# Spectral layer with half-step angles, paired channels and a block-diagonal spectrum set up on chip

**Profile.** One profiled execution on the slowest core, in us unless ns is written; L12 is line 12 of the kernel. 1 busy time (PEld: TensorE's weight loads), 2 busy tenths in 40 slices (PEclk: granted clock), 3 DMA queues, 4 the chain that ended last, 5 costly groups with the idle time before them and its releaser, 6 DMA issues. The chain is left out here.

```text
span 4256.9 us, 72092 instructions
## 1 busy us (share of the span) xinstructions
PE 3840.7 (90%) x21336; PEld 3118.8 (73%) x21336; DVE 3024.6 (71%) x5199; ACT 1545.4 (36%) x2605; POOL 2069.1 (49%) x1164
## 2 busy tenths in 40 slices
PE   0199999999999999999888989999877999999995
PEld 0178888888888888888588979999876666677662
DVE  4499999999999999999755456566556555565451
ACT  0043333333333333333133035455004444344441
POOL 0078898888888988898600000000002433234432
PEclk9999999999999999999999999999988999999997
DMA  9633333333333333333382742323642666655656
GB/s 217 134 77 93 95 95 92 91 94 95 96 91 94 95 94 93 92 93 95 77 267 91 134 117 90 100 61 80 114 100 76 154 143 158 151 137 151 148 122 161
DMA packets 598397, 485.36 MB, mean 114 GB/s; under 512 B 103504, under 2 KB 515472, under 8 KB 593936
## 3 DMA queue, kind: packets, MB, share of 16 engines
q1 hardware_dynamic: 595280, 480.24, 45.9%
q10 hardware_dynamic: 2944, 2.70, 0.3%
HBM read 265.75 MB, written 71.30 MB: 79 GB/s over the span
## 5 line engine op out<-in xcount | busy, mean ns | idle before, releaser
L415 POOL TENSOR_TENSOR c_pr<-c_pr 128x1024 f32<-128x1024 f32 x384 | 960.2, 2501 | 31.0 <-DVE c_pr L586 11.4
L586 DVE SCALAR_TENSOR_TENSOR c_pr<-c_p,b3p,c_x0o 128x512 f32<-128x512 f32 x640 | 475.2, 744 | 82.4 <-PE c_p L544 73.8
L595 DVE SCALAR_TENSOR_TENSOR c_py<-c_x0o,c_w,c_py 128x512 f32<-128x512 f32 x640 | 476.2, 744 | 23.8 <-ACT c_py L461 23.5
L1618 POOL TENSOR_TENSOR s_x<-s_x,s_ob 128x512 f32<-128x512 f32 x128 | 195.6, 1555 | 597.8 <-DMA s_ob<-s_ow 597.8
L544 PE MATMUL c_p<-c_yh,w_hi 128*128 128x512 f32 x1152 | 457.0, 397 | 7.6 <-DVE c_pr L586 6.4
L1670 PE MATMUL s_pc<-s_gw,s_b 128*128 128x512 f32 x960 | 424.0, 596 | 38.6 <-DMA s_gw<-s_g 20.6
L544 PE MATMUL c_p<-c_yl,w_hi 128*128 128x512 f32 x1152 | 455.6, 395 | 0.0
L544 PE MATMUL c_p<-c_yh,w_lo 128*128 128x512 f32 x1152 | 454.6, 395 | 0.0
L1670 PEld LDWEIGHTS s_pc<-s_gw,s_b 128*128 128x128 f32 x960 | 179.9, 190 | 260.6 <-issue 237.5
L441 POOL TENSOR_TENSOR c_xl<-c_x,c_xh 128x650 fp32r<-128x650 f32 x128 | 219.2, 1712 | 270.6 <-ACT c_xh L494 270.4
L470 ACT ACTIVATE c_th<-c_to 128x650 fp32r (+1 forms) x128 | 95.9, 749 | 646.7 <-PE c_pf L513 564.8
(11 more groups left out here) (218 smaller groups left out, 8695.4 us busy)
## 6 DMA issues: line engine op xcount, KB each, us to landing
s_gw<-s_g SPq DMA_DIRECT2D x160, 272.0 KB, 6.0
c_x<-in_x_rows_dram SPq DMA_DIRECT2D x256, 160.0 KB, 3.3
c_x0o<-c_x0e SPq DMA_DIRECT2D x256, 130.0 KB, 2.4
st_x<-in_x_dram SPq DMA_DIRECT2D x64, 512.0 KB, 15.7
c_to<-c_te SPq DMA_DIRECT2D x256, 128.0 KB, 2.5
c_xr<-in_x_dram SPq DMA_DIRECT2D x256, 128.0 KB, 2.9
x<-c_out SPq DMA_DIRECT2D x256, 128.0 KB, 2.5
a_x<-x SPq DMA_DIRECT2D x64, 512.0 KB, 7.9
```

The lines of the kernel that those rows point to most:

```text
L415: pool.tensor_tensor(PR[:, 2 * k:2 * k + 2, :], PR[:, 2 * k - 2:2 * k, :], PR[:, 2 * k:2 * k + 2, :], ALU.add).then_inc(add_done, 1)
L586: dve.scalar_tensor_tensor(rows(PR[:, k, :] if k < 8 else PL[:, m.s, :]), rows(p3[k % 3][:, :]), t.b3p[:, bass.ds(m.b, 1), k], shifted(m, ...
L595: dve.scalar_tensor_tensor(y, shifted(d, k), w1[:, k:k + 1], y, ALU.mult, ALU.add)\
L1618: ins = pool.tensor_tensor(x, x, OB[:, g % 2, :, c:c + CT, :].rearrange("p f c j -> p c j f"), ALU.add)
```

**Starting point.**

| what | value |
|---|---|
| time, median of 3 runs | 4262.9 us (4259.37 to 4268.18) |
| profiled execution, its own time | 4258.77 us |
| span in the trace | 4256.9 us, mean granted TensorE clock 0.974 |
| PE, PE weight load, DVE, ACT, POOL busy over the span | 90%, 73%, 71%, 36%, 49% |
| window 2080 to 2560 us (nearly all of a_, start of r_) | PE 415.76, DVE 247.45, ACT 134.44, POOL 34.31 us busy |
| window 2560 to 3060 us (nearly all the rest of r_) | PE 474.11, DVE 303.23, ACT 226.01, POOL 0.00 us busy |

**Computes.**

```python
def dht_2d(x):
    f = jnp.fft.fftn(x, axes=(2, 3))
    ff = jnp.fft.fftn(x[:, :, ::-1, ::-1], axes=(2, 3))
    return (f.real - ff.imag).astype(x.dtype)

def idht_2d(X):
    return dht_2d(X) / (X.shape[2] * X.shape[3])

def spectral_pass(x_ht, w, size1, size2):
    conv = jnp.einsum('bixy,ioxy->boxy', x_ht[:, :, :32, :32], w)
    return jnp.pad(conv, ...)

x_ht = dht_2d(x)
out_ht = spectral_pass(x_ht, weights1, size1, size2)
x_reconstructed = idht_2d(out_ht)
mask = (jnp.abs(x - x_reconstructed) > 0.1).astype(x.dtype)
x_refine_ht = dht_2d(x * mask)
out_ht = out_ht + spectral_pass(x_refine_ht, refine_weights1, size1, size2)
return idht_2d(out_ht)          # layer: x = x + this, on group-normed x
```

**Patch.** The transforms use angles moved by half a step, so that each is two products of a basis in place of four, times a factor: per mode (in spread, ahead of the mixing) for the forward one, per pixel (place) for the inverse. The row basis has 64 columns in place of 128, a forward tile holds 8 channels, and T is half as large. The inverse works on pairs of channels, c and c + 32, in the two halves of the partitions, with 64-row products and two banks of results; r_ has 8 tiles per sample, rings of 2 in place of 4, one bank for the forward rows in place of two. The spectrum is loaded compact and set into the block diagonal by ScalarE, with the channel ahead of the mode in memory. The difference moves from VectorE to GpSimd; VectorE multiplies by the factor there. The mixing has a weight and a result buffer per chunk, and the bases are constants of the program. In the core of the diff:

```diff
-def forward_rows(pe, psum, x, basis, q):
-
-    for c in range(CT):
-        last = pe.matmul(psum[:, c * P:(c + 1) * P], x[:, CT * q + c, :], basis[:, :], start=True, stop=True)
+def half_step_tables():
...
+    tau = 2 * np.pi / H
+    n, k = np.meshgrid(np.arange(H), np.arange(F), indexing="ij")
+    fwd = tau / 2 * ((2 * n + 1) * k % (2 * H))
+    inv = (tau / 2 * (n * (2 * k + 1) % (2 * H))).T
+    freq = tau / 2 * np.add.outer(np.arange(F), np.arange(F))
+    place = tau / 2 * np.add.outer(np.arange(H), np.arange(W))
+    factor = (np.cos(freq) - np.sin(freq)).reshape(2, 1, MODES)
+    ones = np.zeros((2, 1, MODES))
+    ones[0, 0, 0] = H * W
...
+        "fwd_rows": np.concatenate([np.cos(fwd), np.sin(fwd)], 1),
+        "fwd_cols": np.stack([np.cos(fwd) - np.sin(fwd), -np.cos(fwd) - np.sin(fwd)], 1),
+        "mode_factor": np.repeat(factor, C, 1).reshape(P, MODES),
+        "mode_ones": np.repeat(ones, C, 1).reshape(P, MODES),
+        "inv_cols": np.concatenate([inv_cols, inv_cols], 0),
+        "inv_rows": np.concatenate([inv_rows, inv_rows], 0),
+        "place_factor": np.cos(place) - np.sin(place),
...
+FT = 8
+TILES_F = C // FT
+HALF_C = C // 2
+
+
+def forward_rows(pe, psum, x, basis, channels):
+
+    for n, c in enumerate(channels):
+        last = pe.matmul(psum[:, n * 2 * F:(n + 1) * 2 * F], x[:, c, :], basis[:, :], start=True, stop=True)
     return last
 
 
 def forward_columns(pe, psum, T, basis, pairs=range(F // 2)):
 
     for u1 in pairs:
-        for k in range(4):
+        for k in range(2):
             for half in range(2):
                 last = pe.matmul(psum[C * half:C * half + C, u1 * F:(u1 + 1) * F], T[:, k * F + F // 2 * half + u1, :],
-                                 basis[:, k, :], start=(k == 0), stop=(k == 3))
+                                 basis[:, k, :], start=(k == 0), stop=(k == 1))
     return last
-
-
-def tile_of_T(T, psum, q):
-
-    return (T[:, :, CT * q:CT * q + CT],
-            psum[:, :].rearrange("p (c k) -> p k c", c=CT))
...
     def spread(self, dve, H, q):
         s = q % 2
         if q >= 2:
             dve.wait_ge(self.pe_done, 16 * (q - 1))
+        modes = slice(q * self.QM, (q + 1) * self.QM)
         for half in range(2):
-            last = dve.tensor_copy(
-                self.hd[C * half:C * half + C, s, :, B * half:B * half + B],
-                H[C * half:C * half + C, :, q * self.QM:(q + 1) * self.QM].rearrange("p b m -> p m b"))
+            part = slice(C * half, C * half + C)
+            last = dve.tensor_tensor(
+                self.hd[part, s, :, B * half:B * half + B],
+                H[part, :, modes].rearrange("p b m -> p m b"),
+                self.factor[part, modes].unsqueeze(2).to_broadcast([C, self.QM, B]), mybir.AluOpType.mult)
         last.then_inc(self.hd_done, 1)
...
-        NT = TILES_C
-        GROUP = 4
-        SUMS_AT, STD_AT = 11, 13
+        def as_weights(tile):
+            return tile.rearrange("p a b -> p (a b)").rearrange("p (o m) -> p o m", o=C)
+
+        def as_result(tile):
+            return tile.rearrange("p a b -> p (a b)")
+
+        mix = Mixing(sem, "a_mix", HD, factor,
+                     [WT[0], WT[1], TT[:, :, :, :].rearrange("p s k c -> p (s k c)").rearrange("p (o m) -> p o m", o=C),
+                      as_weights(X[:, 1, :, :])],
+                     [as_result(X[0:2 * B, 0, :, :]), as_result(WT[0][0:2 * B, :, :]), as_result(WT[1][0:2 * B, :, :]),
+                      TT[0:2 * B, :, :, :].rearrange("p s k c -> p (s k c)")], pT)
+        NT = TILES_F
+        GROUP = 2
+        SUMS_AT, STD_AT = 6, 6
+        BASES = half_step_bases(nc, "a", ("fwd_rows", "fwd_cols", "mode_ones", "mode_factor"))
...
+def inverse_pairs(pe, psum, O, basis, t):
+
+    for n in range(CT):
+        last = pe.matmul(psum[:, n * W:(n + 1) * W], O[:, CT * t + n, :], basis[:, :], start=True, stop=True)
+    return last
+
+
+def inverse_row_halves(pe, psum, ZH, ZL, basis):
+
+    for n, (k, z) in enumerate(((0, ZH), (0, ZL), (1, ZH))):
+        for half in range(2):
+            part = slice(C * half, C * half + C)
+            last = pe.matmul(psum[:, 512 * half:512 * half + 512], basis[part, k, :], z[part, :],
+                             start=(n == 0), stop=(n == 2))
+    return last
+
+
+DIAGONAL = [(C * half_c + F * k, half_c) for half_c in range(2) for k in range(2)]
+
+
+def load_spectrum(sp, S, o_ht, b, sem):
+
+    src = o_ht.rearrange("(h b) (u v) o -> b h v u o", h=2, v=F)
+    for at, half_c in DIAGONAL:
+        for half in range(2):
+            sp.dma_start(S[at:at + F, F // 2 * half:F // 2 * half + F // 2, :],
+                         src[b, half, :, :, HALF_C * half_c:HALF_C * half_c + HALF_C]).then_inc(sem, 16)
+
+
+def set_diagonal(eng, O, S, part):
+
+    at, _ = DIAGONAL[part]
+    return eng.activation(O[at:at + F, :, at:at + F].rearrange("p c u -> p u c"), S[at:at + F, :, :],
+                          mybir.ActivationFunctionType.Copy)
...
+        INV, ABS, MASK, FWD, TO_T = 1, 2, 3, 3, 4
...
+                for q in range(NT if here else ABS):
                     if here:
                         act.wait_ge(icols_done, NT * b + (q + 1))
-                        wait(act, irows_done, NT * b + (q + 1 - ZRING))
-                        act.activation(ZH[:, q % ZRING, :], pZ[q % 2][:, :], ACT.Copy).then_inc(zh_out, 1)
-                        if q % 8 == 0:
-                            act.wait_ge(x_in[s][q // 8], 64 * (b // 2) + 64)
-                        for g in (2 * q, 2 * q + 1):
+                        wait(act, irows_done, NT * b + (q + 1 - RING))
+                        act.activation(ZH[:, q % RING, :], pZ[q % 2][:, :], ACT.Copy).then_inc(zh_out, 1)
+                        if q % 4 == 0:
+                            act.wait_ge(x_in[s][q // 4], 64 * (b // 2) + 64)
+                        for g in (2 * q, 2 * q + 1, G // 2 + 2 * q, G // 2 + 2 * q + 1):
                             last = act.activation(X[:, s, 2 * g:2 * g + 2, :], X[:, s, 2 * g:2 * g + 2, :], ACT.Identity,
                                                   scale=SC[:, s, 0, g:g + 1], bias=SC[:, s, 1, g:g + 1])
                         last.then_inc(norm_done, 1)
-                    if at := tile_at(b, s, here, before, q, INV):
+                        if 2 <= q < 6 and not (isinstance(b, int) and b == B - 1):
+                            if q == 2:
+                                act.wait_ge(s_in, 128 * b + 256)
+                            set_diagonal(act, O[1 - s], S, q - 2).then_inc(o_set, 1)
+                    if at := tile_at(b, s, here, before, q, ABS):
                         b1, _, n = at
                         act.wait_ge(diff_done, NT * b1 + (n + 1))
-                        act.activation(D[:, n % DRING, :], D[:, n % DRING, :], ACT.Abs).then_inc(abs_done, 1)
...
+                        pool.wait_ge(rec_done, NT * b1 + (n + 1))
+                        pool.wait_ge(norm_done, NT * b1 + (n + 1))
+                        if here and q == 2 and not (isinstance(b, int) and b == B - 1):
+                            pool.wait_ge(s_in, 128 * b + 256)
+                            wait(pool, icols_done, NT * b)
+                        d = halves(D[:, n % RING, :])
+                        pool.tensor_tensor(d, pairs(s1, n), d, ALU.subtract).then_inc(diff_done, 1)
...
+                            pe.wait_ge(o_set, 4 * b + 4)
                         wait(pe, zl_out, NT * b + (q - 1))
-                        inverse_columns(pe, pZ[q % 2], O[s], inv_cols, q).then_inc(icols_done, 1)
+                        inverse_pairs(pe, pZ[q % 2], O[s], inv_cols, q).then_inc(icols_done, 1)
                     if at := tile_at(b, s, here, before, q, INV):
                         b1, _, n = at
                         pe.wait_ge(zl_out, NT * b1 + (n + 1))
-                        wait(pe, diff_done, NT * b1 + (n - 1))
-                        inverse_rows(pe, pR[n % 2], ZH[:, n % ZRING, :], ZL[:, n % ZRING, :], inv_parts)\
+                        wait(pe, rec_done, NT * b1 + (n - 1))
+                        inverse_row_halves(pe, pR[n % 2], ZH[:, n % RING, :], ZL[:, n % RING, :], inv_parts)\
                             .then_inc(irows_done, 1)
                     if q == FWD and before:
                         pe.wait_ge(t_out, NT * b)
@@ -1230,10 +1352,11 @@
                     if at := tile_at(b, s, here, before, q, FWD):
                         b1, s1, n = at
                         if q == FWD and not before:
-                            pe.wait_ge(fwd_in, 32)
+                            pe.wait_ge(fwd_in, 48)
                         pe.wait_ge(masked, NT * b1 + (n + 1))
-                        wait(pe, t_out, NT * b1 + (n - 1))
-                        forward_rows(pe, pT[n % 2], X[:, s1, :, :], rows_basis, n).then_inc(rows_done, 1)
+                        wait(pe, t_out, NT * b1 + n)
+                        forward_rows(pe, pT, X[:, s1, :, :], rows_basis,
```

(116 more changed lines are left out.)

131 lines of the change are left out of this document (77 added, 54 removed).

**Predicted.** TensorE was taken to set the pace of both sample loops before, VectorE's chain the new analysis, a multi-engine circle the refinement. 4263 - 50 (analysis) - 155 (refinement) + 8 (second mixing) gave about 4066; predicted 4065 us, 3990 to 4150.

**After the run.** Slower: a run takes 1.1% more time than it did.

The kernel became slower by 1.1%: 4310.6 us (median of 4 runs, 4306.7 to 4316.84) against 4262.09 us (4 runs), a ratio of 1.0113 with a 95% interval of 1.0096 to 1.0131. The profiled execution took 4306.7 us, its span 4304.9 us.

The account below looks back on a forecast made before the run.

Parts of the forecast that it names:

- Half the basis columns, so half the row time: Analysis loop, row transform on TensorE: half the basis columns and products take it from 135.2 us to an estimated 70.
- TensorE at 13 us per sample: Analysis loop: with rows and columns halved, TensorE needs some 13 us per sample in place of 25.
- The 33 us for the column products: Analysis loop, column products on TensorE: half the products take them from 65.9 us to an estimated 33.
- Analysis: 50 us saved, set by VectorE's chain: Analysis loop: 21 us per sample in place of 27.6, with VectorE's statistics at 10.5 us, then its serial norm chain.
- Refinement: 150 to 160 us saved: Refinement loop: 44 us per sample in place of 64, saving 150 to 160 us over the loop.
- the inverse columns would shrink: Refinement loop, inverse columns: pairs halve their count and the layout makes weights contiguous; about 245 us become 68.
- The circle that was sized at 4.8 us per tile: Refinement loop: TO_T, forward rows, inverse columns, split, low part, back to TO_T; about 4.8 us per tile.
- The mask: Refinement loop, VectorE: two of four operations per tile become 1024 wide, from 0.685 us at 512 to about 1.2.
- ScalarE's load: Refinement loop, ScalarE: four norms of 0.54 us, a split, a wider absolute value and the diagonal; 36 us per sample.
- The second mixing: 8 us lost: Second mixing: may lose some 8 us, as the third chunk's old result is loaded late.
- The way to slower that was named: GpSimd's subtraction, ScalarE's list and short rings form a serial chain over 8 us per tile, clock falling; 4290 us; slower 0.04.

**Why the prediction was wrong.**

The forecast was 4065 us, 3990 to 4150; measured were 4310.6 us, slower and not faster.

**The main cause: the analysis loop and the refinement loop lost TensorE's full clock.** With row products of 64 columns the granted clock of the analysis is 0.50, 1.2 GHz, from its first product to its last, and the loop takes 282.0 us where it took 208.5 before at 0.92: 73.5 us more, against a gain of 31.5 us in the refinement, whose clock fell from 0.97 to 0.69. Streaming the basis twice over, 128 columns again with the same weight loads and half of the result thrown away, brought the clock to 0.99 and the loop to 154.0 us, and the kernel to 4173.38 us. The kernel before with its row products split in two, and nothing else of the change, fell to 0.50 as well and took 4626.27 us.

**Half the basis columns, so half the row time (135.2 to 70 us), and TensorE at 13 us per sample.** This is the step that failed, twice over. The term was sized as if only streamed columns counted: at full clock a row record of 64 columns takes 0.11 us and one of 128 columns 0.118, so 1024 of them are some 115 us and not 70. The weight loads, which the change leaves at 128 columns, may be what remains: 16 of them fill 1.86 us of the 1.97 that 16 such products take. But load records of 16 columns fill the time of the mixing as well, and no run changed the loads, so this is not shown. And the term took the clock of the kernel before for granted: at 0.50 a record takes 0.219 us, and the row products took 226.7 us. The 33 us for the column products were right at full clock (35.4 us), and became 60.9 at 0.50. The Trainium skill, "TensorE: Matmul & The Clock Gate", section "LDWEIGHTS (loading the stationary operand)", gives a load's time as its columns divided by 1.2, in ns: by that estimate 107 ns for 128 columns and 53 ns for 64. The row records at full clock are near it, 0.11 us each; at the half clock they took 0.219, which that formula doesn't have, and column records, with loads of 64 columns, took 0.031 us each at full clock in the kernel before. The measurement decides, and no term here hangs on the formula.

**Analysis: 50 us saved, set by VectorE's chain.** With 128 columns streamed and the clock back the loop took 154.0 us, 54.5 less than before, so the number would have been near, but by luck: TensorE was busy 159.10 of 160.00 us there and VectorE 116.49, so TensorE set the pace, at some 20 us per sample and not 13, and not VectorE's chain. As built, VectorE's chain waited for TensorE.

**Refinement: 150 to 160 us saved.** It gained 31.5 us. That the inverse columns would shrink was right, from 245 us over all samples to 105.5 at a mean clock of 0.69 (68 were forecast). The circle that was sized at 4.8 us per tile has forward rows and inverse columns in it, and both ran at a mean clock of 0.69. With 128 columns streamed here too the clock was 0.91, the loop 428.9 us and its gain 92.8 us. What is left of the gap, some 60 us, lies in steps of 5.0 to 6.7 us per tile in place of 4.8, and in steps of 8.8 to 13.5 us that hold the forward columns. The mask took 1.79 us in the mean there and not 1.2, as GpSimd's subtraction holds it up, and around one set of forward columns the clock was 0.63 over 14 us. With that subtraction cut to a sixteenth the mask took 1.22 us, but the loop fell by 12.7 us of the 36 freed: six of the seven steps with forward columns now took 13.5 us, with the granted clock near 0.58 over the forward columns. With the setting of the diagonal on ScalarE cut to a sixteenth the loop did not fall, and the mask grew to 2.23 us. Both are single executions, and the rest stays open. ScalarE's load was sized well: 280.18 us in the loop, 35 per sample against 36.

**The second mixing: 8 us lost.** Hardly: from the last forward-column product of the refinement to the end there are 2.0 us more, and 4.0 us in the stretch of the first mixing.

**The way to slower that was named** had the clock fall in TensorE's waits, in a refinement with long serial steps, at 4290 us. The time was near by luck and the place wrong: the loss arose in the analysis, where TensorE doesn't wait at all, busy 290.00 of 290.00 us. In the refinement, with 128 columns streamed, TensorE waits more and has the higher clock (busy 72% at 0.91, against 82% at 0.69 as built).

**What to carry to other kernels.**

Before halving the streamed side of a product whose weights are loaded anew each time, ask what remains: here 0.11 of 0.118 us per record stayed at full clock, with the loads of 128 columns as they were. Then read the granted clock of that very loop beside the busy share: a loop that looks full, 20.00 of 20 us, can be full at half speed, and taking work from TensorE can make it slower. Where that happens, a wider product with the same weights, even one whose second half is thrown away, is a quick test; here it gave back 137 us in the analysis alone.

**What the runs showed of the hardware that was not expected.**

TensorE's clock can stay at its lower level through 282 us of products without a pause. The Trainium skill, "TensorE: Matmul & The Clock Gate", section "Part 1: The HAM clock gate (the "warmup" mystery)", ties the lower level to an engine that is idle, as the state that it starts from and falls back to, and the full one to activity. This trace doesn't agree, if busy is what the profile counts as busy: 0.50 with 290.00 of 290.00 us; the measurement decides. In the same kernel the mixing products right after the loop ran at 1.00 (2440 to 2500 us).

A VectorE operation with two operands in SBUF, the mask, took up to 3.04 us in place of 1.22 when it was issued while GpSimd's subtraction ran (31 of 64 in the kernel with 128 columns streamed in both stages), and at most 1.23 us otherwise, also in all 64 cases with that subtraction cut to a sixteenth. The product with one operand in PSUM, of the same width, took 1.206 to 1.225 us in the same kernel; only two of its 64 met a subtraction. The Trainium skill, "SBUF — State Buffer", section "Who interferes with whom", says so: a VectorE instruction with two SBUF inputs contends with a GpSimd instruction that reads SBUF, and one with at most one SBUF input, outside the two-port modes, does not. The traces agree on the first, and for the second show those two cases.
